# Group sums by block transposes on VectorE, and a new order of loads and buffers in the output projection

**Profiler page.** The page is one execution under the profiler, slowest core; times in us unless marked ns, Lnnn a source line. Parts: engine busy times, 40 slices in busy tenths (PEclk is TensorE's granted clock), DMA queues, the critical chain, the costliest instruction groups (busy, mean ns, idle before and its releaser), DMA issues.

```text
span 3822.8 us, 49145 instructions; the slowest of 8 cores (3804.5 to 3822.8 us)
## 1 busy us (share of the span) xinstructions
PE 3696.8 (97%) x17692; PEld 1729.8 (45%) x17692; DVE 2415.8 (63%) x2536; ACT 980.7 (26%) x1644; POOL 1025.4 (27%) x974
## 2 busy tenths in 40 slices
PE   6999999999999999999899999999999999999889
PEld 4444444444444444444444444444444444444334
DVE  7878878687776867777264644346545535566646
ACT  5312223232332323223122221122222222123121
POOL 1211355555544444443200000002101200212414
PEclk9999999999999999999999999999999999999989
DMA  6244773836648274563735443333433433344745
GB/s 158 39 130 132 138 125 75 141 80 118 104 91 149 61 129 98 94 105 89 146 113 212 175 153 128 137 134 126 154 142 127 158 141 126 144 163 157 232 167 168
DMA packets 127791, 502.66 MB, mean 131 GB/s; under 512 B 12992, under 2 KB 21184, under 8 KB 109632
## 3 DMA queue, kind: packets, MB, share of 16 engines
q1 hardware_dynamic: 69824, 350.59, 26.4%
q0 software_dynamic: 57728, 148.93, 23.6%
HBM read 436.55 MB, written 130.02 MB: 148 GB/s over the span
## 4 chain that ended last, share of the span: by engine, by line
PE 85%; DMA 5%; DVE 3%; DVEq 2%; issue 2%; POOL 1%; ACT 1%; SPq 0%; ACTq 0%; POOLq 0%
PE pb L870 10%; PE pb L869 10%; PE pb L1006 10%; PE pb L1007 10%; PE pb L1008 10%; PE pb L886 10%; PE pb L887 10%; PE pb L1010 3%; PE pb L1011 3%; PE pb L1012 3%; DMA acc<-stg 3%; DMA wr<-wall 1%; PE pb L856 1%; DMA fx<-xr 1%; DVEq L1085 1%
## 5 line engine op out<-in xcount | busy, mean ns | idle before, releaser
L886 PE MATMUL pb<-hh,trn 128*128 128x512 bf16 x2048 | 780.1, 381 | 21.0 <-ACT stg L1441 20.0
L887 PE MATMUL pb<-hl,trn 128*128 128x512 bf16 x2048 | 780.0, 381 | 0.0
L869 PE MATMUL pb<-xnh,trn 128*128 128x512 bf16 x2048 | 776.2, 379 | 1.5 <-DVE trn L1102 1.3
L870 PE MATMUL pb<-xnl,trn 128*128 128x512 bf16 x2048 | 776.2, 379 | 0.0
L1006 PE MATMUL pb<-wo,xo 128*128 128x512 bf16 x1792 | 679.9, 379 | 4.0 <-DVE wo L1149 4.0
L1007 PE MATMUL pb<-wo,xo 128*128 128x512 bf16 x1792 | 679.8, 379 | 0.0
L1008 PE MATMUL pb<-wo,xo 128*128 128x512 bf16 x1792 | 679.7, 379 | 0.0
L1061 DVE TENSOR_REDUCE s<-raw 128x256 f32<-128x2048 bf16 (+1 forms) x124 | 457.3, 3689 | 99.7 <-DMA raw<-w1d 49.9
L1010 PE MATMUL pb<-xo,wo 128*128 128x512 bf16 x896 | 344.6, 385 | 47.6 <-DVE wo L1149 44.8
L1460 ACT CAST wo<-wr 128x1024 bf16<-128x1024 f32 x192 | 200.7, 1045 | 670.4 <-DVEq L1138 207.2
L1011 PE MATMUL pb<-xo,wo 128*128 128x512 bf16 x896 | 344.1, 384 | 0.0
(11 more groups left out here) (160 smaller groups left out, 4243.0 us busy)
## 6 DMA issues: line engine op xcount, KB each, us to landing
xo<-xop SPq DMA_DIRECT2D x70, 2048.0 KB, 7.9
acc<-stg POOLq DMA_DIRECT2D x256, 256.0 KB, 6.0
wr<-wall SPq DMA_DIRECT2D x32, 2048.0 KB, 13.7
raw<-w1d POOLq DMA_DIRECT2D x64, 512.0 KB, 7.8
raw<-w2d POOLq DMA_DIRECT2D x64, 512.0 KB, 5.8
xo<-aop SPq DMA_DIRECT2D x14, 1536.0 KB, 7.8
xt<-xd SPq DMA_DIRECT2D x16, 1024.0 KB, 6.4
xop<-bgo SPq DMA_DIRECT2D x16, 1024.0 KB, 7.9
```

Of the source, the lines that this page charges most:

```text
L869: e.matmul(pb[n % 3][:], w[:, k, :], xnh[:, k, t], start=(k == 0), stop=False)
L870: r = e.matmul(pb[n % 3][:], w[:, k, :], xnl[:, k, t], start=False, stop=(k == 15))
L886: e.matmul(pb[3 + k % 2][:], lhs, hh[:, j, t], start=(j == 0), stop=False)
L887: r = e.matmul(pb[3 + k % 2][:], lhs, hl[:, j, t], start=False, stop=(j == 7))
```

**Timings so far.**

- time before, median of 3 runs: 3822.04 us
- the profiled execution: its time: 3824.31 us
- the profiled execution: span of the slowest core: 3822.8 us
- TensorE busy: 3696.8 us, 97%
- VectorE busy: 2415.8 us, 63%
- ScalarE busy: 980.7 us, 26%
- GpSimd busy: 1025.4 us, 27%
- spans of the 8 cores: 3804.5 to 3822.8 us

**Task.**

```python
def _L0_attn_ref(x, w_qkv, w_proj, b_proj):
    ...
    qkv = (x @ w_qkv.T).reshape(B, N, 3, C)
    q, k, v = (qkv[:, :, 0], qkv[:, :, 1], qkv[:, :, 2])
    ...
    q = jax.nn.relu(to_heads(q))
    k = jax.nn.relu(to_heads(k))
    v = to_heads(v)
    v_pad = jnp.pad(v, ((0, 0), (0, 0), (0, 1), (0, 0)), constant_values=PAD_VAL)
    vk = jnp.einsum('bhen,bhdn->bhed', v_pad, k)
    out = jnp.einsum('bhed,bhdn->bhen', vk, q)
    out = out[:, :, :-1] / (out[:, :, -1:] + EPS)
    out = out.reshape(B, C, N).transpose(0, 2, 1)
    return out @ w_proj.T + b_proj

def _ternary_weight(w, group_size):
    wb = w.astype(jnp.bfloat16)
    wg = wb.reshape(-1, group_size)
    scale = jnp.clip(jnp.mean(jnp.abs(wg), axis=-1, keepdims=True), 1e-08, None)
    q = jnp.clip(jnp.round(wg / scale), -1.0, 1.0)
    qs = (q * scale).reshape(w.shape).astype(w.dtype)
    return w + jax.lax.stop_gradient(qs - w)

w1 = _ternary_weight(W_fc, 64)
h = jnp.square(jax.nn.relu(jnp.einsum('bsd,hd->bsh', x, w1)))
hn = _rms_norm(h)
w2 = _ternary_weight(W_proj, 64)
return jnp.einsum('bsh,dh->bsd', hn, w2)
...
# x is (4, 2048, 2048), float32; the hidden size is 8192, a head has 32 channels
xn = _layernorm(x, axis=-1)
x = x + _L0_attn_ref(xn, ...) + _L0_ffn_ref(xn, ...)
```

**Patch.** From unit 4 on, the matmul of the group sums and the early `reduce` are gone. In `ternary`, a new function `group_scale` does the same reduction over the raw weights, transposes the sums in 32x32 blocks on VectorE, adds neighbours along the free axis, forms the scale, spreads it over its group and transposes back; each of the steps is separated by a drain. In the query and output projections each `wr` load is issued one unit sooner in SyncE's order, and in all projections it goes ahead of an operand load instead of behind it, and in the last group two of the four buffers are named free earlier, since a subtraction of two weight buffers moves into an earlier unit (`prep_low`). In the output stage the result is written over the `fa` tile; there are six of these instead of three, four `fx` instead of three, with semaphores of their own, and one work tile `fo`.

```diff
     neg = at("neg", [2048], BF16, F0 + 135168)
-    s1 = [at(f"s1{i}", [256], F32, F0 + 139264 + 1024 * i) for i in range(2)]
+    s1 = at("s1", [256], F32, F0 + 139264)
+    s1t = at("s1t", [256], F32, F0 + 140288)
+    s4 = at("s4", [64], F32, F0 + 139264)
+    s4b = at("s4b", [256], BF16, F0 + 139264 + 512)
     sc = at("sc", [256], BF16, F0 + 141312)
...
-    fa = [at(f"fa{i}", [512], F32, F0 + 98304 + 8192 + 2048 * i) for i in range(3)]
-    fx = [at(f"fx{i}", [512], F32, F0 + 142848 + 8192 + 2048 * i) for i in range(3)]
-    fo = [at(f"fo{i}", [512], F32, F0 + 135168 + 2048 * i) for i in range(3)]
+    fa = [at(f"fa{i}", [512], F32, F0 + (98304 + 8192 + 2048 * i if i < 4 else 135168 + 2048 * (i - 4)))
+          for i in range(NF)]
+    fx = [at(f"fx{i}", [512], F32, F0 + 142848 + 8192 + 2048 * i) for i in range(4)]
+    fo = at("fo", [512], F32, F0 + 139264)
...
                 g, pos = divmod(n, 7)
-                if g < 7 and pos >= 3:
-                    i = {3: 1, 4: 2, 5: 0, 6: 3}[pos]
+                free = {1: 1, 4: 2, 5: 0, 6: 3} if g == 6 else {3: 1, 4: 2, 5: 0, 6: 3}
+                if g < 7 and pos in free:
+                    i = free[pos]
                     e.wait_ge(s_wop, 4 * (n + 1))
                     e.dma_start(out=wr[i][:].rearrange("p k t -> p (k t)"), in_=wall[g + 1, i, :, :]
...
                 for c in cs[:2]:
                     store_q(c)
+                load_wr(n + 1)
                 load_op(n + 2)
-                load_wr(n)
                 for c in cs[2:]:
                     store_q(c)
             for m in range(16, 70):
                 n, blk = LOADS[m]
+                if blk == 0 and n > 15:
+                    load_wr(n - 1)
                 load_op(m)
-                if blk == 0:
-                    load_wr(n - 1)
...
             def load_f(f):
                 o, th = out_tile(OUTS[f])
-                if f >= 3:
-                    e.wait_ge(s_fo, f - 2)
+                if f >= NF:
+                    e.wait_ge(s_out[f % NF], 16 * (f // NF))
+                elif f < 4:
+
+                    e.wait_ge(s_evd, EV_DVE[BASE[6] - 1])
                 else:
-
+                    e.wait_ge(s_vk, 128)
+                e.dma_start(out=fa[f % NF][:], in_=acc[o, th, :, :]).then_inc(s_fl[f % NF], 16)
+
+            def load_x_in(f):
+                o, th = out_tile(OUTS[f])
+                if f < 4:
                     e.wait_ge(s_evd, EV_DVE[BASE[6] - 1])
-                e.dma_start(out=fa[f % 3][:], in_=acc[o, th, :, :]).then_inc(s_fl[f % 3], 16)
-                e.dma_start(out=fx[f % 3][:], in_=xr[o, :, 512 * th:512 * th + 512]
-                            ).then_inc(s_fl[f % 3], 16)
+                else:
+                    e.wait_ge(s_pre, 2 * (f - 4) + 2)
+                e.dma_start(out=fx[f % 4][:], in_=xr[o, :, 512 * th:512 * th + 512]
+                            ).then_inc(s_fx[f % 4], 16)
 
             def store_y(f):
                 o, th = out_tile(OUTS[f])
                 e.wait_ge(s_fo, f + 1)
-                e.dma_start(out=y[o, :, 512 * th:512 * th + 512], in_=fo[f % 3][:]
-                            ).then_inc(s_out[f % 3], 16)
-                if f + 3 < 32:
-                    load_f(f + 3)
+                e.dma_start(out=y[o, :, 512 * th:512 * th + 512], in_=fa[f % NF][:]
+                            ).then_inc(s_out[f % NF], 16)
+                if f >= 2 and f - 2 + NF < 32:
+                    load_f(f - 2 + NF)
+                if f + 4 < 32:
+                    load_x_in(f + 4)
 
             load_q(30)
-            for f in range(3):
+            for f in range(NF):
                 load_f(f)
+                if f < 4:
+                    load_x_in(f)
             for n in range(42, 56):
                 fs = [OIDX[tt] for tt in range(FIRST[("u", n)], LAST[("u", n)] + 1) if tt in OIDX]
                 for f in fs[:3]:
                     store_y(f)
                 m = LAST[("u", n)]
                 m = TILES[m][1] + 2
+                if n == 42:
+                    load_q(31)
+                load_wr(n + 1)
                 if m < NL:
                     load_op(m)
-                    if n == 42:
-                        load_q(31)
-                    if n < 49:
-                        load_wr(n)
                     load_tail(m)
                 for f in fs[3:]:
                     store_y(f)
-            for i in range(3):
-                e.wait_ge(s_out[i], 16 * len(range(i, 32, 3)))
+            for i in range(NF):
+                e.wait_ge(s_out[i], 16 * len(range(i, 32, NF)))
...
             def group_sums(u):
-                if u >= NUNIT:
-                    return
                 if u >= 1:
                     e.wait_ge(s_sc, u)
                 a, n = quarters(u)
-                if u < NPS:
-
-                    if u == 0:
-                        e.wait_ge(s_bo, 1)
-                    e.wait_ge(s_ab, u + 1)
-                    for k in range(a):
-                        r = e.matmul(pb[5][:, 0:n], bo[:, 0 if is_up(u) else 1, :],
-                                     ab[u % 2][:, n * k:n * k + n], start=(k == 0), stop=(k == a - 1))
-                    r.then_inc(s_bs, 1)
-                    return
-                e.wait_ge(s_red, u + 1 - NPS)
-                e.matmul(pb[5][:, 0:n], ct[:, 0 if is_up(u) else 1, :], s1[u % 2][:, 0:n],
-                         start=True, stop=True).then_inc(s_bs, 1)
+                if u == 0:
+                    e.wait_ge(s_bo, 1)
+                e.wait_ge(s_ab, u + 1)
+                for k in range(a):
+                    r = e.matmul(pb[5][:, 0:n], bo[:, 0 if is_up(u) else 1, :],
+                                 ab[u % 2][:, n * k:n * k + n], start=(k == 0), stop=(k == a - 1))
+                r.then_inc(s_bs, 1)
...
                     for h, n in enumerate(up_groups(u)):
                         up(n)
-                        if h == 0:
-                            group_sums(u + 4)
-                            if u - 1 in STU:
-                                spread(STU[u - 1])
+                        if h == 0 and u - 1 in STU:
+                            spread(STU[u - 1])
                 else:
                     for k in range(4):
                         down(32 * (u // 16) + 4 * (u % 16 - 8) + k)
-                        if k == 1:
-                            group_sums(u + 4)
-                            if u - 1 in STU:
-                                spread(STU[u - 1])
+                        if k == 1 and u - 1 in STU:
...
-            def reduce(u):
-                if u >= NUNIT or u < NPS:
-                    return
+            def group_scale(u):
+
                 a, n = quarters(u)
+                g = 4 if is_up(u) else 8
                 e.wait_ge(s_raw[u % RR], 16 * (u // RR + 1))
-                if u >= 2:
-                    e.wait_ge(s_bs, u - 1)
-                e.tensor_reduce(s1[u % 2][:, 0:n], raw[u % RR][:].rearrange("p (k t) -> p t k", k=a),
-                                AXX, ALU.add, apply_absolute_value=True).then_inc(s_red, 1)
+                e.tensor_reduce(s1[:, 0:n], raw[u % RR][:].rearrange("p (k t) -> p t k", k=a),
+                                AXX, ALU.add, apply_absolute_value=True)
+                e.drain()
+                e.transpose(s1t[:, 0:n], s1[:, 0:n])
+                e.drain()
+                e.tensor_reduce(s4[:, 0:n // g], s1t[:, 0:n].rearrange("p (a g) -> p a g", g=g),
+                                AXX, ALU.add)
+                e.drain()
+                e.tensor_scalar(s4b[:, 0:n].rearrange("p (a g) -> p a g", g=g),
+                                s4[:, 0:n // g].rearrange("p (a o) -> p a o", o=1).broadcast_to([128, n // g, g]),
+                                1.0 / 64.0, 1e-8, ALU.mult, ALU.max)
+                e.drain()
+                e.transpose(sc[:, 0:n], s4b[:, 0:n])
 
             def ternary(u, between=None):
 
@@ -1079,9 +1088,12 @@
                 if u:
 
                     e.wait_ge(s_trn, u)
-                e.wait_ge(s_bs, u + 1)
-                e.tensor_scalar(sc[:, 0:n], pb[5][:, 0:n], 1.0 / 64.0, 1e-8, ALU.mult, ALU.max
-                                ).then_inc(s_sc, 1)
+                if u < NPS:
+                    e.wait_ge(s_bs, u + 1)
+                    e.tensor_scalar(sc[:, 0:n], pb[5][:, 0:n], 1.0 / 64.0, 1e-8, ALU.mult, ALU.max
+                                    ).then_inc(s_sc, 1)
+                else:
+                    group_scale(u)
                 e.drain()
                 e.tensor_scalar(hf[:, 0:n], sc[:, 0:n], 0.5, None, ALU.mult)
                 e.tensor_scalar(nh[:, 0:n], sc[:, 0:n], -0.5, None, ALU.mult)
...
                 elif idx == 4:
-                    e.tensor_tensor(d[:, s, :], d[:, s, :], c[:, s, :], ALU.subtract)
-                    e.drain()
+                    if kind != "p":
+                        e.tensor_tensor(d[:, s, :], d[:, s, :], c[:, s, :], ALU.subtract)
+                        e.drain()
```

(45 more changed lines are left out.)

**Outcome.** Faster: a run takes 1.2% less time than it did.

The changed kernel takes 3775.4 us (median; 3772.4 to 3776.3), against 3822.0 us for the kernel before in the same series: a ratio of 0.988 (95% interval 0.986 to 0.990), 46.6 us less.

The account below looks back on a forecast made before the run. The prediction took TensorE to bound both stages, provided VectorE kept under its pace. It summed 40 us for matmuls, 10 for scale waits, less 4 at the start, plus 20 for loads: 66 us, so 3756 us, range 3728 to 3790 us.

Parts of the forecast that it names:

- two terms: The gains forecast for the first stage, 46 us, and for the projections, 20 us.
- TensorE bounds both stages, as long as VectorE stays under its pace.: Whatever leaves TensorE's stream comes off the time; in the first stage it is busy 398.3 of 400 us.
- The matmuls are worth 40 us.: First stage: taking the group-sum matmuls of 124 units off TensorE saves about 40 us.
- The 1.3 us that VectorE gains fit into 3.4 us of idle time per unit.: First stage: VectorE's added transposes, reduction, spread and drains, less one PSUM read, fit its idle time.
- the give-back of 4 us: Start of the kernel, where VectorE is the busier engine: 4 us of the gain is lost again.
- The 12.1 us that TensorE waited for the scale should mostly go.: First stage: most of TensorE's wait for VectorE's scale disappears, counted as 10 us.
- The sooner loads are worth 20 us.: Output projection: weight loads issued a unit sooner, with more buffers, save 20 of 25.6 us of TensorE's waits.
- The way to a slower kernel: First stage: transposes and drains add 5 us per unit, VectorE exceeds its idle time, giving about 3954 us.

**Why the total came out inside the range from two terms that were not right.**

The measured gain was 46.6 us where 66 us were forecast, inside the range. That is in good part luck: the first stage was forecast to give 46 us and gave about 2, the projections were forecast to give 20 us and gave 46.0, and the two errors cancel in part.

**Main cause.** The gain comes from the projection half: weight loads issued sooner, and more output tiles. With that half alone the kernel took 3776.7 us against 3822.7 us, 46.0 us less; with the new order of the loads and the earlier subtraction alone, 3789.0 us. With the group sums by transposes alone it took 3820.9 us, 1.8 us less, in one execution; added to the projection half they took off 1.3 us.

**TensorE bounds both stages, as long as VectorE stays under its pace.** The first half held for the kernel before. The condition did not hold in the changed one: TensorE is still busy 97% of the span, but VectorE's lateness gave back in waits what the removed matmuls had freed.

**The matmuls are worth 40 us.** This held as a size. Taking the matmuls out without putting the exchange on VectorE gave 33.0 us, while 12.2 us of waits for the scale went and 18.6 us of waits for `hl` came; 33.0 + 18.6 - 12.2 is 39.4 us.

**The 1.3 us that VectorE gains fit into 3.4 us of idle time per unit.** This is the step that failed, and the give-back of 4 us with it. The addition was 1.74 us per unit by busy time (2631.2 less 2415.8 us over 124 units), and 1.86 us in a unit at full pace, where gaps stand between the short steps. Of the 1.74 us only about 1.0 us is the new instructions' own time less the old one's; nearly all the rest is instructions that ran longer when GpSimd was at work at the same time (last section). How much of the wait this part makes is not shown. Worse, the idle time is a mean over the stage. In the first chunks and in every `up` stretch, where two `hl` tiles per unit are added to the ternary work, VectorE has little left: between 200 and 600 us it was busy 314.4 us of 400 before and 366.8 us after. The stretches before, core 2, then after, core 4, in columns of PE, PEld, DVE, ACT, POOL, granted clock, DMA share and GB/s:

```profile
200.00:600.00 400.00, 392.84 (x1848) 184.46 (x1847) 314.38 (x321) 101.43 (x179) 130.89 (x144) 1.00 0.60 127
```

```profile
200.00:600.00 400.00, 382.20 (x1768) 174.35 (x1767) 366.81 (x410) 98.57 (x175) 128.72 (x144) 0.98 0.59 127
```

The lag is paid where TensorE needs the chunk's `hl`, the low part of the hidden values, at the start of its `down` units: 39 us in eight waits, the longest 14.1 us, ending at 190.9 us. So 4 us were set for a give-back that measured 39 us, with another 4.4 us for the diagonals and the time at the low clock. Leaving out the exchange between partitions took 22.6 us off the changed kernel; moving only the large reduction ahead again took nothing off (3780.5 us, 5.1 us more). The added work on VectorE is thus the cause in the changed kernel, not the reduction's place. Without the exchange the place did count: 3752.8 us with the late reduction, 3743.7 us with the early one. Of the 17 to 20 us of waits that stay without the exchange, no run shows how they divide: TensorE, rid of its matmuls, reaches the `down` units sooner, and VectorE was also busier than in the kernel before (331.3 against 304.1 us from 1000 to 1400 us).

**The 12.1 us that TensorE waited for the scale should mostly go.** They went, but TensorE now waits for another product of VectorE, `hl`.

**The sooner loads are worth 20 us.** The mechanism was right and the term too small: it measured 46.0 us. The forecast read one stretch, 3600 to 3700 us, with 25.6 us of waits for split weights, and took off some of it for loads that meet. Over both projection parts TensorE waited 44.8 us for them before and 10.5 us with the projection half alone, and another 4.0 us of the same wait, at the first key/value unit, went too: 38.3 us in all. The forecast did not look at the query part, which alone became 12 us shorter on core 2. The other 7.7 us fit the clock, which rose with the waits gone, but no run prices that. The output projection on core 2, before and after (granted clock third from the end):

```profile
3469.00:3822.00 353.00, 308.48 (x1391) 136.73 (x1388) 217.70 (x205) 72.46 (x92) 124.14 (x90) 0.94 0.55 182
```

```profile
3453.00:3773.00 320.00, 302.43 (x1389) 135.22 (x1387) 226.75 (x205) 72.35 (x92) 136.76 (x90) 0.98 0.60 201
```

Matmuls after a long wait ran at half pace in this case (0.43 us apart after the 14.07 us wait, then 0.22 us). The Trainium skill, "TensorE: Matmul & The Clock Gate", section "What's actually happening", describes a gate with two states, 1.2 GHz when the engine has been idle and 2.4 GHz when it has been busy; the granted clock of 0.50 and then 1.00 agrees. An estimate of a removed wait should carry this tail.

**The way to a slower kernel**, 5 us more per unit, did not come: it was 1.74 us. Even that was enough to take back nearly all that the removed matmuls gave.

**What to carry to other kernels.**

Before moving work from the bounding engine to one with idle time, read that engine's busy share stretch by stretch, and find the place where the bounding engine needs its last product: here 3.4 us of mean idle time per unit did not hold 1.74 us of added work, and some 40 us of removed matmuls bought 1.8 us. Price a new instruction also while the other engines are at work, not only alone. Where a queue issues transfers in fixed order, look for loads that stand behind stores of results: moving them up, with a buffer released and a subtraction made earlier, was worth 33.7 us here for no added work. Add up such waits over the whole stage, not over one part of it, and add the time at the low clock behind each.

**What the runs showed of the hardware that was not expected.**

Means are of 600 to 1750 us, core 4 of the changed kernel and core 2 of the kernel before. "Met" means that an arithmetic instruction of GpSimd ran during some part of the instruction, by the timelines of the two engines.

```profile
L1102 DVE TENSOR_TENSOR trn<-pos,sc 128x2048 bf16<-128x2048 bf16 x80 | 98.0, 1226 | 11.8 <-issue 0.5
```

```profile
L1114 DVE TENSOR_TENSOR trn<-pos,sc 128x2048 bf16<-128x2048 bf16 x81 | 113.9, 1407 | 28.0 <-PE pb L899 17.4
L1067 DVE TENSOR_SCALAR s4b<-s 128x256 bf16<-128x256 f32 x41 | 31.2, 760 | 3.1
```

- A 32x32 block transpose of 128x256 took 445 ns and of 128x128 about 312 ns, in f32 and in bf16 alike, and just as long where it met GpSimd as where it did not.
- The spread that writes `s4b` (both widths, 81 in all) took 0.23 to 0.35 us in the 41 cases that did not meet GpSimd, and 1.04 us in the mean, up to 3.70 us, in the 40 that did. The instruction that it replaces, which read PSUM, took 0.28 to 0.43 us in either case.
- The multiplication that writes `trn` took 1.22 to 1.23 us in the 63 of 81 cases that did not meet GpSimd, and 2.04 us in the mean, up to 5.96 us, in the other 18. In the kernel before, 79 of 80 did not meet it. The multiplication that joins `pos` and `neg` went the same way: 15 of 81 met GpSimd, at 1.95 us in the mean, against none of 80 before. So the new order made more of them meet; which part of the change shifts them is not shown.
- The 128x256 reduction over `raw` took 3.71 us in the mean where it met GpSimd and 3.67 us where it did not. The Trainium skill, "SBUF — State Buffer", section "Who interferes with whom", says that a VectorE instruction with two SBUF inputs contends with GpSimd instructions that read SBUF, and that a reduction never does. The rows on `trn` and on the reduction agree.
- Per unit, what VectorE gained in this stretch is then 0.76 us for the two transposes, 0.35 us for the short reduction and 0.26 us for the spread where it met nothing, less 0.36 us for the old instruction: 1.0 us. The spread's meetings with GpSimd add 0.39 us, and three multiplications with longer means add 0.18, 0.13 and 0.05 us.
- A wait of 14.07 us was followed by ten matmuls at 0.43 us instead of 0.22 us, with a granted clock of 0.50.
